# Angle reduction in three VectorE steps, through a conversion to 32-bit integers

**Profiler page.** How to read it: one execution, slowest core, us unless ns; L and a number is a source line. 1 busy time by engine, 2 the same in 40 slices (tenths; PEclk the granted TensorE clock), 3 DMA queues, 4 the chain that set the end, 5 groups by cost and what they waited for, 6 DMA issues and landing times.

```text
span 825.1 us, 12340 instructions
## 1 busy us (share of the span) xinstructions
PE 787.5 (95%) x4746; PEld 465.9 (56%) x4746; DVE 720.6 (87%) x1161; ACT 575.9 (70%) x580; POOL 147.7 (18%) x114
## 2 busy tenths in 40 slices
PE   1887998999999999999999999999999999999998
PEld 0646474574745647475564747556474655747443
DVE  6799898989989899988888988888988888885897
ACT  4498877687676868686785767678586767856660
POOL 6405203003121304011030201203030020000001
PEclk9999899999999999999999999999999999999999
DMA  8927321518191827536090733609168370802023
GB/s 282 184 52 198 108 53 51 107 23 212 24 190 36 178 52 167 64 107 124 26 204 1 182 49 96 134 11 191 29 137 94 90 141 1 179 1 77 1 77 127
DMA packets 152090, 83.74 MB, mean 101 GB/s; under 512 B 138352, under 2 KB 138480, under 8 KB 152032
## 3 DMA queue, kind: packets, MB, share of 16 engines
q1 hardware_dynamic: 145280, 61.99, 36.2%
q0 software_dynamic: 5664, 18.88, 9.5%
q10 hardware_dynamic: 1088, 2.10, 0.7%
HBM read 24.28 MB, written 16.78 MB: 50 GB/s over the span
## 4 chain that ended last, share of the span: by engine, by line
PE 63%; DVE 5%; ACT 3%; issue 1%; DVEq 0%; ACTq 0%
PE bank L347 20%; PE bank L408 19%; PE bank L435 14%; PE bank L449 10%; DVE chain L845 2%; ACT chain L601 0%; DVE h L1017 0%; DVE r L1009 0%; DVE chain L976 0%; DVE stats L1030 0%; DVE kv_lo L1000 0%; DVE chain L951 0%; ACT chain L627 0%; ACT chain L624 0%; DVE chain L941 0%
## 5 line engine op out<-in xcount | busy, mean ns | idle before, releaser
L347 PE MATMUL bank<-xT_hi,wact_hi 128*128 128x256 f16 x768 | 115.4, 276 | 8.4 <-DMA xT_hi<-x_hi 5.3
L271 POOL DMA_INDIRECT h<-table,rows x64 | 97.3, 1520 | 146.3 <-DMA out<-h 130.5
L347 PE MATMUL bank<-xT_lo,wact_hi 128*128 128x256 f16 x768 | 115.4, 276 | 2.8 <-DMA xT_lo<-x_lo 2.8
L347 PE MATMUL bank<-xT_hi,wact_lo 128*128 128x256 f16 x768 | 114.4, 274 | 0.0
L435 PE MATMUL bank<-wval_hi,kv_hi 128*128 128x512 f16 x256 | 98.0, 383 | 7.8 <-DVE kv_lo L1000 7.2
L408 PE MATMUL bank<-wrec_hi,xT_hi 128*128 128x512 f16 x384 | 98.6, 379 | 2.1 <-ACT bank L544 1.8
L408 PE MATMUL bank<-wrec_lo,xT_hi 128*128 128x512 f16 x384 | 98.5, 379 | 0.1
L408 PE MATMUL bank<-wrec_hi,xT_lo 128*128 128x512 f16 x384 | 98.5, 379 | 0.0
L435 PE MATMUL bank<-wval_lo,kv_hi 128*128 128x512 f16 x256 | 98.0, 383 | 0.0
L435 PE MATMUL bank<-wval_hi,kv_lo 128*128 128x512 f16 x256 | 98.0, 383 | 0.0
L449 PE MATMUL bank<-wffn_hi,q 128*128 128x512 f16 x256 | 97.0, 379 | 0.0
(11 more groups left out here) (123 smaller groups left out, 1375.0 us busy)
## 6 DMA issues: line engine op xcount, KB each, us to landing
out<-h SPq DMA_DIRECT2D x15, 1024.0 KB, 5.5
xs<-xo SPq DMA_DIRECT2D x16, 448.0 KB, 3.5
chain<-w_act SPq DMA_DIRECT2D x4, 512.0 KB, 5.8
h<-w_rec ACTq DMA_DIRECT2D x4, 512.0 KB, 6.8
h<-table,rows POOLq DMA_INDIRECT x64, 5.8
q<-w_val SPq DMA_DIRECT2D x1, 1024.0 KB, 7.4
h<-w_ffn POOLq DMA_DIRECT2D x1, 1024.0 KB, 5.9
q<-w_var POOLq DMA_DIRECT2D x1, 1024.0 KB, 6.9
```

The source lines that it names most:

```text
L271: pool.indirect_dma_start(h[:, j % SLOTS, t, :], None, table, bass.IndirectOffsetOnAxis(ap=rows[:, TT * j + t:TT * j + t + 1], axis=0),).t ...
L347: ins = pe.matmul(dst.rearrange("p (s t) -> p s t", s=NSEQ), wact[a][:, kind, k, c * P:(c + 1) * P], xT[i % 2][b][:, kind, :, k, :], start ...
```

**Starting point.**

- median of 3 runs: 825.27 us
- span of the profiled execution: 825.1 us
- TensorE busy: 787.5 us, 95% of the span
- VectorE busy: 720.6 us, 87%
- ScalarE busy: 575.9 us, 70%
- TensorE's waits for `kv_lo` (L1000), in order: 4.40 us before 81.74, 2.11 us before 128.27, and 0.7 us in the tail
- value-product matmuls, start to start: 0.43 us for the first 12 after 81.74, then 0.22 us
- chain of waits, by engine: PE 63%, DVE 5%, ACT 3% of the span

**Reference program.**

```python
xv = sigmoid(relu(einsum('btk,ck->btc', ct, W_act)))       # ct: the row before beside the row
re, im = xv.reshape(B, T, C // 2, 2)[..., 0], xv.reshape(B, T, C // 2, 2)[..., 1]
m = cummax(sqrt(re * re + im * im), axis=1)
re, im = re / m, im / m
re_p, im_p = associative_scan(cmul, (re, im), axis=1)      # product of complex numbers along T
kv = stack([re_p, im_p], -1).reshape(B, T, C)
out = einsum('btk,ck->btc', kv, W_val) * r ** 4
```

**Change tried.** Before, four VectorE steps per block: multiply by 1/2pi and add a large constant (which rounds), subtract the constant and multiply by -2pi, add the sum of angles, clamp. After, three: multiply by 1/2pi with a 32-bit integer output, one step that multiplies the integers by -2pi and adds the sum of angles, clamp. The clamp writes to the half of `z` that the sine then overwrites, and the absolute value is taken of the unclamped rest, so that it waits for the second step and no longer for the clamp.

```diff
 def sines(i):
                 act.preload_act_table_set("trig_and_small")
+                act.wait_ge(s_rest, i + 1)
+                act.activation(cd[:, :, 1, :], cd[:, :, 0, :], ACT.Abs).then_inc(s_abs, 2)
                 act.wait_ge(s_ang, i + 1)
-                act.activation(cd[:, :, 1, :], cd[:, :, 0, :], ACT.Abs).then_inc(s_abs, 2)
-                act.activation(z[:, :, 1, :], cd[:, :, 0, :], ACT.Sin).then_inc(s_sin, 2)
+                act.activation(z[:, :, 1, :], z[:, :, 1, :], ACT.Sin).then_inc(s_sin, 2)
...
 def pair_sines(i):
                 act.preload_act_table_set("trig_and_small")
-                act.wait_ge(s_ang, i + 1)
+                act.wait_ge(s_rest, i + 1)
                 for p in range(PAIRS):
                     act.activation(cd[:, p, 1, :], cd[:, p, 0, :], ACT.Abs).then_inc(s_abs, 1)
-                    act.activation(z[:, p, 1, :], cd[:, p, 0, :], ACT.Sin).then_inc(s_sin, 1)
+                    act.wait_ge(s_ang, i + 1)
+                    act.activation(z[:, p, 1, :], z[:, p, 1, :], ACT.Sin).then_inc(s_sin, 1)
...
 def reduce_angle(i):
-                k, total = cd[:, :, 0, :], cd[:, :, 1, :]
+                rest, total = cd[:, :, 0, :], cd[:, :, 1, :]
+                whole = rest.bitcast(I32)
                 dve.wait_ge(s_turn, 4 * i + 4)
-                dve.tensor_scalar(k, total, 1 / TWO_PI, MAGIC, ALU.mult, ALU.add).then_inc(s_k1, 1)
-                dve.wait_ge(s_k1, i + 1)
-                dve.tensor_scalar(k, k, MAGIC, -TWO_PI, ALU.subtract, ALU.mult).then_inc(s_k2, 1)
-                dve.wait_ge(s_k2, i + 1)
-                dve.tensor_tensor(k, k, total, ALU.add).then_inc(s_k3, 1)
-                dve.wait_ge(s_k3, i + 1)
-                dve.tensor_scalar(k, k, PI_IN, -PI_IN, ALU.min, ALU.max).then_inc(s_ang, 1)
+                dve.tensor_scalar(whole, total, 1 / TWO_PI, None, ALU.mult).then_inc(s_whole, 1)
+                dve.wait_ge(s_whole, i + 1)
+                dve.scalar_tensor_tensor(rest, whole, -TWO_PI, total, ALU.mult, ALU.add).then_inc(s_rest, 1)
+                dve.wait_ge(s_rest, i + 1)
+                dve.tensor_scalar(z[:, :, 1, :], rest, PI_IN, -PI_IN, ALU.min, ALU.max).then_inc(s_ang, 1)
```

More of the change, by code:

```diff
@@ L38 @@
 EXP_MASK = 0x7F800000
-MAGIC = 1.5 * 2.0 ** 23
 TWO_PI = float(np.float32(2 * np.pi))
@@ L165, in tower_kernel @@
         s_tanh, s_atan, s_turn = sem("s_tanh"), sem("s_arctan"), sem("s_angle_scan")
-        s_k1, s_k2, s_k3, s_ang = sem("s_turns"), sem("s_whole"), sem("s_reduced"), sem("s_angle")
+        s_whole, s_rest, s_ang = sem("s_whole_turns"), sem("s_reduced"), sem("s_angle")
         s_abs, s_sin, s_parts = sem("s_abs"), sem("s_sin"), sem("s_parts")
```

**Predicted.** TensorE was taken to bound the kernel from about 266 to 762 us, with gains only in the first blocks and the tail. The terms 0.85 + 1.1 + 0.7 = 2.65 us gave 822.4 us, range 819.0 to 824.8.

**After the run.** About level: a run takes 0.4% less time than it did.

The kernel with the change takes 823.12 us (median of 8 executions, 819.75 to 824.29); the kernel before, 825.17 us (8 executions beside it, 824.74 to 828.23). The ratio is 0.996 with a 95% interval of 0.9944 to 0.9975, so between 2 and 5 us are gained. The profiled execution has a span of 822.5 us (825.1 before). Busy times: TensorE 786.3 us, VectorE 709.2 us (720.6 before: 16 steps of 0.69 us gone), ScalarE 575.8 us.

A forecast was written before the change was run, and what follows sets the result against it.

The forecast's parts named there:

- VectorE's time in the middle: From about 266 to 762 us TensorE bounds the kernel, so VectorE time saved there is worth nothing.
- Prices of the new steps: Per block, one 0.69 us VectorE step goes; conversion 0.69, two-operand step 1.22 and clamp 0.69 us stay, at floating-point prices.
- The way to a slower kernel: Integer operands double both steps (1.4 and 2.4 us), the angle comes 0.5 us later, about 826.5 us; slower: chance 0.07.
- Block 0: 0.85 us of TensorE's 4.4 us wait for the low part goes; ScalarE's table load ends at 72.60 us.
- Block 1: The absolute value follows the table load without a wait, so TensorE's 2.11 us wait stays.
- The angle of block 4: TensorE's 1.1 us wait for the copied bank vanishes; the gain is 0.9 us if the conversion costs 1.22 us.
- The tail: VectorE and ScalarE gain about 1.2 us, but TensorE waited only 0.7 us there, so 0.7 us is gained.
- A bonus: Behind block 0's wait, cut to 3.55 us, the clock may not drop, saving 2.5 us over twelve matmuls; chance a third.

**Why the prediction was right.**

The forecast was 822.4 us within 819.0 to 824.8, and 823.12 us were measured. The main cause of the gain: TensorE, which sets the time, stood idle four times at the end of an angle chain that the change made shorter. Three of these waits went away (0.63, 1.06 and 0.66 us) and one fell from 4.40 to 3.56 us, because the angle was ready for ScalarE about 1.4 us sooner and VectorE had 0.7 us less to do in each block. From a fixed point ahead of the first angle (a matmul of block 1's activation product) to the end, the profiled executions took 761.0 us before and 757.5 us after.

- **VectorE's time in the middle is worth nothing.** Right. From 270 to 740 us VectorE did 405.8 us of work and no longer 414.1 us, while TensorE was busy for all 470 us in both. Of the 11.4 us that VectorE saved in the whole kernel, most changed nothing.
- **Prices of the new steps, taken at those of the floating-point steps.** Right: 688 ns for the conversion, 1225 ns for the step with integer input, equal to the floating-point steps they replace. The way to a slower kernel, integers at twice the price, did not come about. The Trainium skill, "VectorE: DVE Perf Modes", section "Mode 2×_2P — use both read ports for one tensor", says that an instruction with one tensor source can do two results a cycle even with 4-byte elements, and one with two such tensors cannot; the trace agrees (688 against 1225 ns for the same 1024 columns), for an integer output too.
- **Block 0: 0.85 us of TensorE's 4.4 us wait, capped by ScalarE's table load.** Right: the wait went from 4.40 to 3.56 us, and the absolute value now starts as the load ends. With the angle of block 0 left as before, and the change in all other blocks, the wait was 4.41 us.
- **Block 1: nothing.** Right for the profiled executions: TensorE waited 2.11 us before and after, set by a bank copy that waits for TensorE itself. It does not hold where extra matmuls in block 0's wait keep the clock up: TensorE then comes to block 1 sooner, and waited 2.83 us in the kernel before and 2.11 us with the change.
- **The angle of block 4: 1.1 us, TensorE's wait for a bank that ScalarE copies behind that angle.** Right, and shown by parts: moving the absolute value ahead of the clamp alone left 0.33 us of this 1.06 us wait, three steps alone left 0.32 us, and only both together took it away.
- **The tail: TensorE's whole wait of 0.7 us.** Right: the 0.66 us wait is gone, and the low part is ready 0.65 us before the value product starts (793.69 against 794.34 us), so more could not be had.
- **A term was left out.** The value product in block 3 waited 0.63 us for the low part. The forecast's sum of 2.65 us held nothing for it. With three steps alone the wait disappeared, with the absolute value moved ahead of the clamp alone it stayed at 0.62 us: in that run the sines are long done (169.71 us) when VectorE comes to scale them (171.51 us), so VectorE's own queue is the limit and one step less is what counts.
- **The refill was left out.** In a stream of matmuls each starts before the one ahead has ended (0.22 us apart, at 0.38 us each); the first one behind a wait does not, so a wait costs TensorE a little more than its length. The tail's value product, 48 matmuls, took 10.53 us behind its wait, from its first start, and 10.36 us without one, from the end of the matmul ahead. Three waits that vanished gave back about 0.5 us beyond their length. With block 3 this brings the terms to 0.85 + 1.1 + 0.7 + 0.6 + 0.5 = 3.75 us; the traces show 0.84 + 2.87 = 3.71 us outside the stretch from the first to the second value product, which the clock rules.
- **A bonus, with a chance of a third: behind the shorter wait in block 0 TensorE's clock does not fall.** In the profiled execution it did not come: behind the 3.56 us wait the granted clock was 0.83 between 80 and 100 us, as before, and twelve matmuls ran 0.43 us apart (1.2 GHz). The Trainium skill, "TensorE: Matmul & The Clock Gate", section "Wait — 56ns, not 53.3ns?", gives 426.7 and 215.7 ns between matmuls of 512 columns at the two levels; the trace agrees (0.43 and 0.22 us). When extra matmuls filled most of that wait, the stretch behind it took 44.53 us and no longer 46.67 us, so the bonus is worth 2.1 us, where 2.5 us were forecast. In how many executions the shorter wait brings it stays open. Three of the eight executions have a mean granted clock of 0.998 and are the three fastest (819.75 to 821.39 us). Of all 20 executions of kernels whose trace shows a wait of 3.56 to 3.89 us there, ten have 0.998, and of 47 with 4.40 or 4.41 us (the kernel before beside the experiments, and the change with block 0 left as before) five. That speaks for the bonus and does not show it, since the mean covers the opening too, where the clock also fell in the trace of the change. Most of the gain lies elsewhere: from the second value product to the end of the span the kernel before took 696.8 us, the change 694.0 us, and the change with block 0's angle left as before 693.9 us, with a granted clock of 1.00 up to 740 us in all three. And the kernel before with the same filler matmuls kept its waits of 1.05 us at block 5 and 0.66 us in the tail.

The medians differ by 2.05 us where the terms make 3.7 us. A likely reason is the opening, before any angle, which varies: seven profiled executions reached the fixed point between 61.91 and 66.75 us, and the profiled one of the change was 1.0 us later there than that of before. How the other executions opened is not known. The ratio of 0.996 stands for 3.3 us; its interval (2.1 to 4.6 us of 825) holds the 3.7 us, and the 2.05 us lie at its lower edge. That the forecast's 2.65 us came so near to the difference of the medians is in part luck, since its sum left out two terms of 1.1 us together.

**What to carry to other kernels.**

When one engine is busy nearly all the time, look for the few places where it still waits and price a shortened helper chain there alone: each place gives at most its wait plus a refill (about 0.17 us here), and less if another resource (here a table load) comes next. A chain can be shortened by taking a step out or by letting the next engine start from an earlier result; the two overlap where both reach for the same wait, and differ where the helper's own queue is the limit. To compare traces whose openings vary, measure from a fixed point behind the opening.

**What was not expected of the hardware.**

- The opening, the same work in all seven kernels, ended between 61.91 and 66.75 us in their traces. Of the 4.8 us between the earliest and the latest, 1.0 us is a later start (TensorE waited 11.07 and 12.28 us for the first weights' largest value), 2.2 us come with a DMA wait for transposed input at 34 us that the earliest did not have, and 1.7 us with the lower clock behind it: 32 matmuls took 3.06 and 2.49 us, and 1.92 and 1.91 us in the earliest.
- The lower clock does not go by the length of the wait alone: twelve slow matmuls of 512 columns followed a wait of 3.56 us in one kernel, six a wait of 3.66 us in another. In the kernel before with the filler matmuls a wait of 2.83 us was followed by four matmuls at full speed and only then by slow ones. Behind block 1's waits of 2.11 us all ran at full speed, but behind a wait of 2.27 us in the opening 16 matmuls took 3.06 us instead of 1.92 us.
